# First loads of a transformer block reordered, and one constant matrix moved from GpSimd to ScalarE

### Which function is being tuned?

```python
x = x + depthwise_conv3x3(x, pos_w) + pos_b          # 'SAME'
feat = transpose(x, (0, 2, 3, 1))                     # Q = feat, one row per pixel
blk = feat.reshape(B, 7, 8, 7, 8, C).transpose(0, 1, 3, 2, 4, 5).reshape(B, 49, 64, C).mean(axis=2)
scores = lin(gelu(lin(blk, s1_w, s1_b)), s2_w, s2_b)[..., 0]
K_sel = take_along_axis(blk, top_k(scores, 4))
y_cmp = mha(Q, blk, blk);  y_sel = mha(Q, K_sel, K_sel)
y_win = window_attention_7x7(feat)                    # third set of weights
qn = layernorm(Q, n1_w, n1_b)                         # mean over the 128 channels
g = softmax(lin(qn, g_w, g_b))
y = g[..., 0:1] * y_cmp + g[..., 1:2] * y_sel + g[..., 2:3] * y_win + Q
y = layernorm(y + mlp_with_depthwise_conv(y))
```

### Which lines change?

The load of the image `XF` moves from ScalarE's queue, where it followed `XQ`, to the SP queue, behind the first weights. The constants `cst` are loaded in two pieces: the first 139 of 267 columns where the whole load was, the other 128 behind the image. The centring matrix `cenw` (identity minus 1/128) is no longer a subtraction on GpSimd but an activation with a constant bias on ScalarE, behind the nine diagonal matrices.

```diff
+        negc = sb("negc", [128, 1])
...
         def _(sp):
             sp.dma_start(vec[:], vecs).then_inc(sem("vec_loaded"), 16)
-            sp.dma_start(cst[:], c32).then_inc(sem("cst_loaded"), 16)
+            sp.dma_start(cst[:, 0:CSUM], c32[:, 0:CSUM]).then_inc(sem("cst_loaded"), 16)
             sp.dma_start(W[:, 0:WFIRST], wts[:, 0:WFIRST]).then_inc(sem("wqkv_loaded"), 16)
+            sp.dma_start(XF[:], xf).then_inc(sem("xf_loaded"), 16)
+            sp.dma_start(cst[:, CSUM:], c32[:, CSUM:]).then_inc(sem("w_loaded"), 16)
             sp.dma_start(W[:, WFIRST:], wts[:, WFIRST:]).then_inc(sem("w_loaded"), 16)
             sp.dma_start(row[:], rows).then_inc(sem("w_loaded"), 16)
...
             g.memset(meanw[:], 1.0 / C).then_inc(sem("consts"), 1)
+            g.memset(negc[:], -1.0 / C).then_inc(sem("consts"), 1)
...
             g.tensor_scalar(gw[:], v(V_GW, 3), v(V_N1W), None, ALU.mult).then_inc(sem("gate_rows"), 1)
-            pool.wait_ge(sem("cst_loaded"), 16)
-            pool.wait_ge(sem("consts"), 2)
-            g.tensor_tensor(cenw, ident, meanw[:], ALU.subtract).then_inc(sem("cenw"), 1)
...
-                    pool.wait_ge(sem("w_loaded"), 16 * 2)
+                    pool.wait_ge(sem("w_loaded"), 16 * 3)
...
-            pe.wait_ge(sem("w_loaded"), 16 * 2)
+            pe.wait_ge(sem("w_loaded"), 16 * 3)
...
             act.dma_start(XQ, xq).then_inc(sem("xq_loaded"), 16)
-            act.dma_start(XF[:], xf).then_inc(sem("xf_loaded"), 16)
...
             for t in [4] + SIDE_TAPS:
                 a(diag[:, t, :], ident, ACT.Copy, scale=c1[:, 9:10] if t == 4 else v(V_POSF + t)).then_inc(sem("diag"), 1)
+            act.wait_ge(sem("consts"), 3)
+            a(cenw, ident, ACT.Identity, bias=negc[:]).then_inc(sem("cenw"), 1)
```

### What does the profiler show before the change?

How to read it: one execution, slowest core, us unless ns; L and a number is a source line. 1 busy time by engine, 2 the same in 40 slices (tenths; PEclk the granted TensorE clock), 3 DMA queues, 4 the chain that set the end, 5 groups by cost and what they waited for, 6 DMA issues and landing times.

```text
span 161.9 us, 2728 instructions; the slowest of 8 cores (152.0 to 161.9 us)
## 1 busy us (share of the span) xinstructions
PE 124.3 (77%) x948; PEld 87.0 (54%) x948; DVE 113.1 (70%) x254; ACT 63.7 (39%) x146; POOL 68.8 (43%) x111
## 2 busy tenths in 40 slices
PE   6309977277368509999799998899999996799850
PEld 2004534246247306665565666577778895696630
DVE  0199039998986986965992789632499997997023
ACT  3025157244601001456446642473563364120381
POOL 2029964030869960000890214023244986873100
PEclk9965999655555556999999999999999999655996
DMA  4999998657606400014200000000000000000002
GB/s 97 240 288 272 178 166 145 153 148 128 261 18 155 104 0 0 4 36 102 68 4 1 1 4 2 0 5 0 4 0 0 0 4 0 0 2 0 0 0 99
DMA packets 10746, 10.89 MB, mean 67 GB/s; under 512 B 5486, under 2 KB 10222, under 8 KB 10350
## 3 DMA queue, kind: packets, MB, share of 16 engines
q1 hardware_dynamic: 10446, 8.57, 22.7%
q10 hardware_dynamic: 288, 2.16, 4.8%
HBM read 6.16 MB, written 0.40 MB: 41 GB/s over the span
## 4 chain that ended last, share of the span: by engine, by line
PE 47%; DVE 22%; POOL 13%; DMA 6%; issue 5%; ACT 4%; SPq 0%; POOLq 0%; DVEq 0%; ACTq 0%
PE banks L757 13%; DMA cst<-in_c 6%; PE banks L830 4%; PE banks L794 4%; PE banks L813 3%; PE banks L730 3%; POOL cgw L433 3%; PE banks L777 3%; DVE wn L1216 3%; DVE KM L1087 3%; POOL XQ L465 2%; POOL WT L448 2%; PE banks L785 2%; PE banks L791 2%; PE banks L750 2%
## 5 line engine op out<-in xcount | busy, mean ns | idle before, releaser
L927 ACT ACTIVATE P<-banks 126x480 f32<-126x480 f32 (+5 forms) x32 | 14.5, 452 | 31.7 <-PE banks L813 31.7
L1188 DVE SCALAR_TENSOR_TENSOR AC<-T,vec,AC 128x224 f32<-128x224 f32 (+7 forms) x48 | 26.5, 620 | 0.0
L757 PE MATMUL banks<-D,WT 128*128 128x196 f32 (+2 forms) x144 | 24.2, 333 | 1.1 <-POOL D L534 1.0
L757 PEld LDWEIGHTS banks<-D,WT 128*128 128x128 f32 x144 | 22.7, 226 | 2.4 <-issue 1.6
L478 POOL TENSOR_TENSOR Pn<-Ex,rg 121x392 f32<-121x392 f32 (+1 forms) x14 | 7.3, 541 | 35.8 <-DVE rg L1159 35.8
L777 PE MATMUL banks<-K,Q 126*64 126x196 bf16 (+2 forms) x128 | 9.3, 287 | 9.6 <-DVE G L1233 6.1
L1216 DVE TENSOR_REDUCE wn<-banks 128x4 f32<-128x784 f32 (+2 forms) x16 | 13.6, 884 | 3.2 <-PE banks L777 3.1
L615 PE MATMUL banks<-XQ,WT 128*128 128x448 f32 (+1 forms) x18 | 9.2, 664 | 6.5 <-ACT WT L844 6.5
L777 PEld LDWEIGHTS banks<-K,Q 126*64 126x64 bf16 x128 | 6.2, 130 | 12.7 <-issue 9.3
L452 POOL TENSOR_TENSOR pk<-pr,pk 128x722 bf16<-128x722 f32 (+1 forms) x4 | 5.8, 1469 | 14.7 <-ACT pk L855 14.7
L830 PE MATMUL banks<-P,Vw 126*17 126x120 f32 (+5 forms) x256 | 10.7, 243 | 0.0
(11 more groups left out here) (221 smaller groups left out, 278.0 us busy)
## 6 DMA issues: line engine op xcount, KB each, us to landing
K<-pk SPq DMA_DIRECT2D x18, 122.5 KB, 2.4
XF<-in_xf ACTq DMA_DIRECT2D x1, 1568.0 KB, 12.7
XF<-in_dwr SPq DMA_DIRECT2D x1, 1152.0 KB, 8.0
W<-in_wts SPq DMA_DIRECT2D x1, 1056.0 KB
Q<-pk SPq DMA_DIRECT2D x18, 58.0 KB, 2.1
K<-in_cmask SPq DMA_DIRECT2D x3, 245.0 KB, 14.4
K<-pk SPq DMA_DIRECT2D x6, 96.2 KB, 2.3
XQ<-in_xq ACTq DMA_DIRECT2D x1, 544.5 KB, 7.0
```

The costliest lines, as they stand in the source:

```text
L757: last = mm(bank(b0, C, zn, zn * at0), WT[:, dy, part, C * grp:C * (grp + 1)], D[h][:, part, dy:dy + OUT, :].rearrange("p r c -> p (r c)") ...
L927: a(P[q % 4][0:keys, 0:n], bank(SCORE_BANKS[q % 2], keys, n), ACT.Exp, scale=SCALE).then_inc(sem("w_exp"), 1)
L1188: ve.scalar_tensor_tensor(out=o, in0=src, scalar=v(V_DW + 9 * grp + SIDE_TAPS[k]), in1=o, op0=ALU.mult, op1=ALU.add).then_inc(sem(f"conv{g ...
```

### What were the times without the change?

| | before |
|---|---|
| time, median of 3 runs | 162.66 us (161.56 to 163.55) |
| profiled execution, span of its slowest core | 161.9 us |
| spans of the 8 cores in it | 152.0 to 161.9 us |
| PE busy | 124.3 us, 77% |
| DVE busy | 113.1 us, 70% |
| POOL busy | 68.8 us, 43% |
| ACT busy | 63.7 us, 39% |
| DMA share, 0 to 6 / 6 to 11.5 / 11.5 to 16 / 16 to 23 us | 0.62 / 0.94 / 1.11 / 0.94 |
| PE granted clock in the same stretches | 1.00 / 0.78 / 0.51 / 1.00 |

### Faster or slower?

New time over old: 1.0132, so slower.

The changed kernel takes 163.95 us (median of 20 runs, 162.72 to 165.23) against 163.41 us before (20 runs, 161.56 to 164.11). Some executions of any kernel here are slower as a whole, so the ratios, their intervals and every time from here on count the fast runs alone, and of the two profiles that come from slow runs (both collisions removed, and the centring matrix moved alone) only the start up to the block means is read, where the two dies agree within 0.4 us. Counted so, the changed kernel takes 163.87 us (18 runs), and its ratio to the kernel before is 1.0132, with a 95% interval of 1.0087 to 1.0177. It is a little slower, by less than 2%.

The account below looks back on a forecast made before the run. The prediction took a chain of waits through GpSimd to bound the first 23 us. The image addition starting 5.5 us earlier (19.42 to 13.9), with 5 us reaching the end, gave 157.5 us, between 154.0 and 161.5.

Parts of the forecast that it names:

- starts when the image lands: GpSimd's addition over the image starts 5.5 us earlier, at 13.9 us instead of 19.42.
- VectorE resumes at 17.4: VectorE, waiting for GpSimd's addition over the image until 22.96 us before, goes on at 17.4 us.
- a gain of 4.40 us: At the start, GpSimd no longer builds the centring matrix, which takes 4.40 us off it.
- VectorE, done with its convolution near 15.4, waits for that addition.: In the kernel before, VectorE waits from near 15.4 us until 22.96 for GpSimd's addition over the image.
- TensorE's convolution starts some 3 us sooner.: At the start, TensorE's convolution begins some 3 us sooner, as the smaller block of constants lands earlier.
- The strongest way to the other side: Image queues behind weights, lands at 26 us; addition 6 us later, kernel 169 us; slower by over 2% given 0.06.
- One short operation more on ScalarE: ScalarE gains one operation of 0.3 us at the start, for which nothing on the chain waits.
- 5 of 5.5 us reach the end: Of the 5.5 us gained at the addition's start, 5 reach the kernel's end through a chain of dependent work.

Follow-up runs that it names:

- both collisions removed: The changed kernel with GpSimd's clearing moved ahead of its wait for the vectors and its image addition held until VectorE's edge copies finish; 159.88 us, ratio 0.9878.

### Why was the prediction wrong?

**The main cause.** GpSimd and VectorE could not work side by side where the change put them, and TensorE waited for VectorE. The left features, the columns that VectorE convolves, came at 19.5 us instead of 14.6 (means of the cores): 2.15 us from the first two convolution operations held up by GpSimd's clearing (2.92 us against 0.77), and 3.04 us from the copy of the edges at the convolution's end, held up by its addition over the image (3.51 against 0.47), less 0.2 us of an earlier landing. With GpSimd's clearing moved ahead of its wait for the first load, its addition held until the edge copies were done, and loads and centring matrix left as changed, the kernel took 159.88 us (159.56 to 160.49), 4.0 us less than the changed kernel's 163.87 us (162.72 to 164.92). Against the kernel before, measured beside it at 161.99 us, its ratio is 0.9878, with an interval (0.9706 to 1.0049) that does not exclude equality: even without the collisions the 5 us that the prediction hoped for are not seen.

**The addition "starts when the image lands", and VectorE resumes at 17.4.** This is the first step that failed. Its first half held: the addition started at 13.1 us instead of 17.9 (means). But the sum kept its length at 3.51 us, which it had with VectorE idle. Beside the convolution it took 6.13 us, and it ended 3.4 us after the convolution had. VectorE took up its result at 19.5 us instead of 21.5 (means), 2.0 us earlier and not 5.5. The kernel before held the warning: GpSimd's small subtraction took 1.1 to 4.4 us beside the same convolution, and in every core it ended 0.3 us after the convolution's last operation; with the new loads and the subtraction left on GpSimd, where it came at the convolution's start, it took 0.45 to 0.67 us. The prediction counted its removal as a gain of 4.40 us; most of these were a wait for VectorE, which passed on to the next GpSimd operation.

**"VectorE, done with its convolution near 15.4, waits for that addition."** The prediction treated VectorE's idle time as free to fill and looked only at the addition's result. It did not see that a copy of 96 elements at the end of the convolution would stand behind the addition, nor that the left features had a reader: TensorE's first projection stands in its order ahead of its last three convolution taps. Before, it began at 18.9 us, bound by TensorE's own taps, and the left features had 4.3 us of slack. The delay of 5.0 us used up all of it, and the projection began at 19.7.

**"TensorE's convolution starts some 3 us sooner."** It started 5 us sooner (6.8 against 11.8), and that bought nothing here, as TensorE then stood still for 9.24 us in the profiled core. Its granted clock fell during this wait (0.97 from 14 to 16 us, 0.50 from 16 to 18), and from the first projection to the right features it took 7.0 us instead of 4.65. So the right features came 3.1 us later than before (26.7 against 23.5): 0.8 us from the later projection, 2.3 us from the slower stretch behind it. With spare matmuls in TensorE's wait that stretch fell to 4.8 us, the block means came at 34.1 us instead of 36.2, and the kernel took 162.96 us, 0.9 us less. With the centring matrix moved and the loads as before, the left features were as late (19.9), but TensorE started late and its stretch took 4.85 us; the block means came at 34.7 us, no later than the 35.0 of the kernel before. So, by the block means, the waits of VectorE took away the gain, and the lost clock, itself behind a wait for VectorE, made the small loss. How many of the 163.87 us each is worth is less sure: the runs with spare matmuls overlap with those of the changed kernel.

**"The strongest way to the other side": the image lands at 26 us.** It landed at 12.3, earlier than the 13.9 before. The first weights, which the prediction let land near 13, landed at 7.1 us (14.3 before). The new loads alone, with the centring matrix left on GpSimd, took 162.09 us, ratio 0.9846 (0.9707 to 0.9984). So the loads are not what costs, and it was the removal of GpSimd's subtraction that let the clearing run into VectorE's first operations: with the subtraction in place those took 0.87 us instead of 2.92.

**One short operation more on ScalarE, for which nothing on the chain waits.** This held: 0.39 us, done at 8.8 us, used by TensorE at 10.9.

**5 of 5.5 us reach the end, "as the chain from there is one of dependent work".** This is the second step that failed, and it turned a smaller gain into a loss. Of the 2.0 us that VectorE's sums really gained nothing reached the block means, which came at 36.2 us instead of 35.0. Another path had become the longer one: left features, TensorE's first projection, its last three taps, the right features (the columns that TensorE convolves), the projection of band 1, whose results VectorE takes up ahead of its last sums. In the changed kernel the block means come 9.5 us after the right features, and so they do in four variants of it: the clearing moved ahead, the centring matrix alone, the loads alone, spare matmuls added. By this distance the path would have ended near 33 us in the kernel before (23.5 + 9.5, an estimate), 2 us ahead of the block means: no more than these 2 us could have been gained without earlier right features.

The Trainium skill, in "SBUF — State Buffer", section "Who interferes with whom", says that VectorE and GpSimd share one pair of ports under an exclusive lock: a VectorE copy or tensor-scalar operation can take the pair, and a VectorE operation with two SBUF inputs contends with a GpSimd operation that reads SBUF, not with one that only writes it. The traces agree: GpSimd's clearing delayed the tensor-scalar operation (3.53 us instead of 0.39), its addition delayed the copy (3.51 instead of 0.21), the addition and the two-input convolution excluded each other (6.13 against 3.51 us), and the clearing, which only writes, left the two-input operations alone (6.80 us beside it, 6.79 without).

### What carries over to other kernels?

Before an operation of GpSimd is moved earlier, see what VectorE does at the new time: a duration measured beside an idle VectorE need not hold (3.51 us became 6.13), and the price may fall on VectorE's short copies. An operation that looks slow (4.40 us for 128 elements) may be a wait that moves to its successor when it is removed. Before a saving is carried to the end, look for the next path that could end last, here the one through TensorE. An engine that starts sooner gains nothing if the next thing in its order waits for another engine, and TensorE can lose clock in the meantime.

### What was not expected of the hardware?

The wait was not for one instruction but for a run of them. The same section of the Trainium skill says that whoever issues first has the shared pair for the whole instruction and the other blocks. Here the blocked side waited longer than for one instruction of the other. The second convolution operation of the changed kernel, started at 6.3 us, took 3.53 us, until the last of GpSimd's 18 clearings in a row had ended at 9.70, though none of them took more than 0.56 us; four cores show this, the other four let it in earlier (1.15 us in two, 1.96 in two). The addition, started at 12.42, ended 3.4 us after the last of the convolution's back-to-back operations, in all eight cores, close to the 3.51 us it takes alone; so it seems to have got nowhere until then.

Who wins can also turn out the other way. In core 2 of the changed kernel with 16 spare matmuls added on TensorE the timeline shows

```profile
9.47 10.03 DVE L1041 SCALAR_TENSOR_TENSOR FP<-XQ,vec,FP 128x310 f32<-128x310 f32 x16
...
12.33 3.51 POOL L449 TENSOR_TENSOR WT<-XF 128x1568 f32<-128x1568 f32 x1 [2.92 <-DMA XF<-in_xf]
...
19.43 0.20 DVE L1043 COPY FP<-FP 128x96 f32<-128x96 f32 x1
```

Here the addition took its 3.51 us at once, the convolution lost 3.2 us (10.03 against 6.79), and the copy was free. The same was seen in core 3 and in two cores of the kernel in which only the centring matrix was moved; what decides it, no run here shows.
